# Loading and splitting the second half of an FFN's weights in nine small pieces during its first round

### Which function is being tuned?

```python
h = layernorm(x) * (1 + ca) + sa
x = x + ga * attention(h, Wqvk, Wo)              # causal, 16 heads, softmax
h = layernorm(x) * (1 + cb) + sb
logits = h @ gate_w.T                            # experts 4 to 7 masked out
cw = top-2 of softmax(logits), normalised, spread over the experts
t = silu(einsum('td,edh->teh', h, w1)) * einsum('td,edh->teh', h, w3)
y = einsum('teh,ehd->ted', t, w2)                # 704 hidden per expert
x = x + gb * einsum('te,ted->td', cw, y)
```

### What was edited?

The first half of the weights (two of the four open experts) comes as before, in six pieces through the four slots. The second half comes in nine pieces of four, four and three units of each weight, all through the space of `yT`, which the first round does not use before its end. Each late piece is loaded once the one before it is split. The first unit and the transposed shares wait for the six early pieces only; a unit of the first round that needs a late piece waits for that piece, and the first write to `yT` waits for all fifteen. The order tables of all engines are new. On GpSimd six pieces instead of four now stand before the first mask (`mk.0.0`), and all fifteen pieces still stand before the first `hl.0.0`. TensorE's table has 72 `warm` steps instead of 52, and all of a fourth batch's scores (`sc.3.2`, `sc.3.3`, `pk.3.1`) now stand ahead of or beside the first `g.0.0`; on VectorE the last four `mx` of that batch stand before the first router step.

```diff
-    PIECES = [(name, half, part) for half in range(OPEN // 2) for name in ("w1", "w3", "w2") for part in range(2)]
+    EARLY = [(name, first, n) for name in ("w1", "w3", "w2") for first, n in ((0, FULL + 1), (FULL + 1, FULL))]
+    LATE = [(name, UP + first, n) for first, n in ((0, 4), (4, 4), (8, 3)) for name in ("w1", "w3", "w2")]
+    PIECES = EARLY + LATE
...
         def piece(i):
-            name, half, part = PIECES[i]
-            first, n = (half * UP + part * (FULL + 1)), (FULL + 1, FULL)[part]
+            name, first, n = PIECES[i]
             hi, lo = (w[:, first:first + n, :].rearrange("p u f -> p (u f)") for w in W_CUTS[name])
-            return raw[:, i % 4, 0:n * P], hi, lo
+            return (raw[:, i % 4, 0:n * P] if i < len(EARLY) else yT[:, 0:n * P]), hi, lo
...
+        def cuts_of(name, n):
+
+            return 1 + max(i for i, (w, first, k) in enumerate(PIECES) if w == name and first <= n)
...
             def load_piece(i):
-                if i >= 4:
+                if i > len(EARLY):
+                    sp.wait_ge(w_cut, i)
+                elif i == len(EARLY):
+                    sp.wait_ge(w_cut, len(EARLY))
+                elif i >= 4:
                     sp.wait_ge(w_cut, i - 3)
...
                 elif kind == "g":
...
                     if n == 0:
                         pe.wait_ge(h2_lo_ready, 2 * p + 2)
-                        pe.wait_ge(w_cut, len(PIECES))
+                        pe.wait_ge(w_cut, len(EARLY))
+                    if p == 0 and n >= UP:
+                        pe.wait_ge(w_cut, cuts_of("w1", n))
...
                 elif kind == "yT":
                     dve.wait_ge(down_done, (b + 1) * UNITS)
+                    if b == 0:
+                        dve.wait_ge(w_cut, len(PIECES))
```

The steps `u` and `d` get the same wait for w3 and w2, and `sh.0` waits for the six early pieces. The order tables around the first unit, on TensorE:

```diff
-        "ex.2.0@05 pk.2.1@2 aT.1@7 warm.50@3 ex.2.1@03 qk.4@2 wo.1@5 sc.3.0@06 sc.3.1@24 wg.2.0@0 h2T.1@1 warm.51@6 "
-        "ex.2.2@26 lg.0@0 pk.3.0@1 g.0.0@5 g.0.1@0 ex.2.3@26 g.0.2@4 sp.4@16 sh.0@3 wg.2.1@5 bc.0.0@0 v.3@1 ex.3.0@26 "
+        "sc.3.0@13 v.2@5 pk.2.1@0 bk.1@6 xnT.4@5 warm.51@0 warm.52@0 warm.53@0 warm.54@0 warm.55@0 warm.56@0 "
+        "warm.57@0 sc.3.1@05 aT.1@2 warm.58@7 warm.59@7 wo.1@7 qk.4@4 ex.2.0@02 warm.60@7 warm.61@7 warm.62@7 "
+        "warm.63@7 warm.64@7 pk.3.0@7 ex.2.1@05 warm.65@4 warm.66@4 warm.67@4 warm.68@4 sc.3.2@02 warm.69@4 sc.3.3@46 "
+        "wg.2.0@0 h2T.1@1 warm.70@2 warm.71@2 ex.2.2@24 lg.0@0 pk.3.1@1 g.0.0@6 g.0.1@7 ex.2.3@24 g.0.2@0 sp.4@13 "
```

More of the change, by code:

```diff
@@ L8 @@
     "SP":
-        "load.0 load.1 load.2 load.3 load.4 load.5 load.6 load.7 load.8 load.9 load.10 load.11 store.0 store.1 "
-        "store.2 store.3 ",
+        "load.0 load.1 load.2 load.3 load.4 load.5 load.6 load.7 load.8 load.9 load.10 load.11 load.12 load.13 "
+        "load.14 store.0 store.1 store.2 store.3 ",
     "POOL":
[14 rows of a table removed]
-    "ACT":
[26 rows of a table removed]
[15 rows of a table added]
+    "ACT":
[26 rows of a table added]
     "PE":
         "gw.0@0 cT.0@1 md.0@7 me.0@6 warm.0@0 warm.1@0 warm.2@0 xnT.0@7 warm.3@0 warm.4@0 v.0@0 warm.5@1 warm.6@1 "
[40 rows of a table removed]
[42 rows of a table added]
     "DVE":
[1 row of a table removed]
[1 row of a table added]
         "mx.0.1 mx.0.2 mx.0.3 qklo.1 qm.0.0 mx.0.4 mx.0.5 mx.0.6 mx.0.7 qm.0.1 qklo.2 mx.1.0 mx.1.1 mx.1.2 mx.1.3 "
[21 rows of a table removed]
[21 rows of a table added]
 }
@@ L393, in piece, with runs_of @@
         def piece(i):
-            name, half, part = PIECES[i]
-            first, n = (half * UP + part * (FULL + 1)), (FULL + 1, FULL)[part]
+            name, first, n = PIECES[i]
             hi, lo = (w[:, first:first + n, :].rearrange("p u f -> p (u f)") for w in W_CUTS[name])
-            return raw[:, i % 4, 0:n * P], hi, lo
+            return (raw[:, i % 4, 0:n * P] if i < len(EARLY) else yT[:, 0:n * P]), hi, lo
+        def runs_of(i):
+            _, first, n = PIECES[i]
+            runs = []
+            for u in range(first, first + n):
+                e, k = 2 * (u // UP), u % UP
+                if k < FULL:
+                    new = [(e, k * P, P)]
+                elif k == FULL:
+                    new = [(e, FULL * P, HALF), (e + 1, FULL * P, HALF)]
+                else:
+                    new = [(e + 1, (k - FULL - 1) * P, P)]
+                for expert, row, rows in new:
+                    whole = rows == P and runs and runs[-1][3] % P == 0
+                    if whole and runs[-1][1] == expert and runs[-1][2] + runs[-1][3] == row:
+                        runs[-1][3] += rows
+                    else:
+                        at = runs[-1][0] + runs[-1][3] if runs else 0
+                        runs.append([at, expert, row, rows])
+            return runs
+        def cuts_of(name, n):
+            return 1 + max(i for i, (w, first, k) in enumerate(PIECES) if w == name and first <= n)
         block = ctx.enter_context(nc.Block())
@@ L408, in load_piece @@
             def load_piece(i):
-                name, half, part = PIECES[i]
-                e, to, s = 2 * half, raw[:, i % 4, :], w_in[i]
-                if i >= 4:
-                    sp.wait_ge(w_cut, i - 3)
-                if name == "w2":
-                    rows = to.rearrange("p (u f) -> p u f", f=D)
-                    if part == 0:
-                        sp.dma_start(rows[:, 0:FULL, :],
-                                     w2[e, 0:FULL * P, :].rearrange("(u p) d -> p u d", p=P)).then_inc(s, 16)
-                        sp.dma_start(rows[0:HALF, FULL, :], w2[e, FULL * P:HID, :]).then_inc(s, 16)
-                        sp.dma_start(rows[HALF:P, FULL, :], w2[e + 1, FULL * P:HID, :]).then_inc(s, 16)
-                    else:
-                        sp.dma_start(rows[:, 0:FULL, :],
-                                     w2[e + 1, 0:FULL * P, :].rearrange("(u p) d -> p u d", p=P)).then_inc(s, 16)
-                else:
-                    w = {"w1": w1, "w3": w3}[name]
-                    if part == 0:
-                        sp.dma_start(to[:, 0:HID], w[e, :, :]).then_inc(s, 16)
-                        sp.dma_start(to[:, HID:FIRST], w[e + 1, :, FULL * P:HID]).then_inc(s, 16)
-                    else:
-                        sp.dma_start(to[:, 0:SECOND], w[e + 1, :, 0:FULL * P]).then_inc(s, 16)
+                name, to, s = PIECES[i][0], piece(i)[0], w_in[i]
+                if i > len(EARLY):
[3 more added lines that the diff above has]
+                elif i >= 4:
+                    sp.wait_ge(w_cut, i - 3)
+                for at, e, row, rows in runs_of(i):
+                    if name != "w2":
+                        w = {"w1": w1, "w3": w3}[name]
+                        sp.dma_start(to[:, at:at + rows], w[e, :, row:row + rows]).then_inc(s, 16)
+                    elif rows == HALF:
+                        part, unit = at % P, at - at % P
+                        sp.dma_start(to[part:part + HALF, unit:unit + P], w2[e, row:row + HALF, :]).then_inc(s, 16)
+                    else:
+                        sp.dma_start(to[:, at:at + rows].rearrange("p (u f) -> p u f", f=D),
+                                     w2[e, row:row + rows, :].rearrange("(u p) d -> p u d", p=P)).then_inc(s, 16)
             sp.dma_start(x_sb[:, 0:PTILES, :],
@@ L443, in _ @@
             sp.wait_ge(out_sent, 16 * NPAIR)
-        def piece_in(i):
-            name, _, part = PIECES[i]
-            return 16 * (1 if part else 3 if name == "w2" else 2)
         @block.gpsimd
@@ L667, in _ @@
                     src, hi, _ = piece(b)
-                    act.wait_ge(w_in[b], piece_in(b))
+                    act.wait_ge(w_in[b], 16 * len(runs_of(b)))
                     copied(hi, src).then_inc(w_cut_hi, 1)
@@ L923, in _ @@
                     dst, done = free(*step)
+                    if p == 0 and n >= UP:
+                        pe.wait_ge(w_cut, cuts_of("w3", n))
                     s = expert_slot(n)
@@ L934, in _ @@
                     pe.wait_ge(hid_cut, at + 1)
+                    if p == 0 and n >= UP:
+                        pe.wait_ge(w_cut, cuts_of("w2", n))
                     if n == 0 and p:
```

### What did one profiled run look like?

The page is one execution under the profiler, slowest core; times in us unless marked ns, Lnnn a source line. Parts: engine busy times, 40 slices in busy tenths (PEclk is TensorE's granted clock), DMA queues, the critical chain, the costliest instruction groups (busy, mean ns, idle before and its releaser), DMA issues.

```text
span 360.9 us, 7184 instructions
## 1 busy us (share of the span) xinstructions
PE 329.1 (91%) x2402; PEld 243.2 (67%) x2402; DVE 271.5 (75%) x908; ACT 223.7 (62%) x375; POOL 255.7 (71%) x251
## 2 busy tenths in 40 slices
PE   2887799978899999899999999899999999999994
PEld 2564566655677776576867676676778777787782
DVE  5989767578497999594997968796947846775672
ACT  2653767758956638559566577675765566555661
POOL 8999759573697748537596767477588489578672
PEclk9989869999999999999999999999999999999999
DMA  8222400000000000000100000000100000100000
GB/s 244 105 83 79 135 30 3 2 3 0 2 0 2 4 0 2 0 3 0 31 3 0 3 1 2 0 3 3 29 2 0 2 1 0 30 2 0 0 2 29
DMA packets 9355, 7.54 MB, mean 21 GB/s; under 512 B 988, under 2 KB 8168, under 8 KB 9320
## 3 DMA queue, kind: packets, MB, share of 16 engines
q1 hardware_dynamic: 9152, 6.69, 6.2%
q10 hardware_dynamic: 168, 0.40, 0.3%
HBM read 6.04 MB, written 1.05 MB: 20 GB/s over the span
## 4 chain that ended last, share of the span: by engine, by line
PE 67%; DVE 19%; POOL 5%; issue 4%; ACT 3%; DMA 1%; POOLq 0%; SPq 0%; ACTq 0%; DVEq 0%
PE ps L707 16%; PE ps L709 14%; PE ps L708 14%; DVE ps L1106 6%; PE ps L852 3%; PE ps L813 3%; POOL hid_lo L452 2%; PE ps L836 2%; DVE work L1165 2%; PE ps L825 2%; PE ps L866 2%; PE ps L719 2%; DVE peak L1106 2%; PE ps L799 2%; PE ps L856 1%
## 5 line engine op out<-in xcount | busy, mean ns | idle before, releaser
L452 POOL TENSOR_TENSOR hid_lo<-work,hid_hi 128x512 fp32r<-128x512 f32 x88 | 112.7, 1292 | 48.3 <-ACT hid_hi L581 48.0
L1106 DVE CUSTOM_DVE_ANT_0 ps<-ps,causal 128x256 f32<-128x256 f32 (+1 forms) x256 | 82.2, 393 | 12.6 <-PE ps L813 12.4
L1154 DVE SCALAR_TENSOR_TENSOR work<-work,ps 128x512 f32<-128x512 f32 x88 | 59.2, 683 | 31.4 <-ACT work L687 31.3
L687 ACT ACTIVATE work<-ps 128x512 f32<-128x512 f32 x88 | 52.4, 595 | 45.4 <-PE ps L709 43.8
L1165 DVE TENSOR_TENSOR work<-work,ps 128x512 f32<-128x512 f32 x88 | 59.5, 684 | 14.5 <-PE ps L709 6.4
L581 ACT ACTIVATE hid_hi<-work 128x512 fp32r<-128x512 f32 x88 | 55.2, 631 | 22.8 <-DVE work L1165 15.5
L642 ACT ACTIVATE probs<-ps 128x768 f32<-128x768 f32 x64 | 48.7, 808 | 15.7 <-PE ps L836 15.5
L538 POOL TENSOR_SCALAR_AFFINE_SELECT probs<-probs 128x1024 f32<-128x1024 f32 x32 | 35.3, 1103 | 15.1 <-ACT probs L642 14.8
L707 PE MATMUL ps<-hid_hi,w_hi 128*128 128x512 f32 x88 | 38.3, 435 | 1.4 <-POOL hid_lo L452 1.3
L707 PE MATMUL ps<-h_hi,w_hi 128*128 128x512 f32 x96 | 39.4, 410 | 0.0
L709 PE MATMUL ps<-h_hi,w_lo 128*128 128x512 f32 x96 | 37.8, 394 | 0.0
(11 more groups left out here) (153 smaller groups left out, 630.0 us busy)
## 6 DMA issues: line engine op xcount, KB each, us to landing
work<-in_L_ffn_w_dram SPq DMA_DIRECT2D x8, 320.0 KB, 3.3
work<-in_L_ffn_w_dram SPq DMA_DIRECT2D x4, 352.0 KB, 4.1
out_dram<-x_sb SPq DMA_DIRECT2D x4, 256.0 KB, 2.3
x_sb<-in_L_attn_h_dram SPq DMA_DIRECT2D x1, 768.0 KB, 6.7
oT<-in_L_wmod_dram ACTq DMA_DIRECT2D x1, 384.0 KB, 4.8
x_sb<-in_L_attn_h_dram SPq DMA_DIRECT2D x1, 256.0 KB, 2.8
work<-in_L_ffn_w_dram SPq DMA_DIRECT2D x8, 32.0 KB, 3.0
wqvk_sb<-in_L_attn_Wqvk_dram SPq DMA_DIRECT2D x1, 192.0 KB, 4.7
```

The source lines that it names most:

```text
L452: return nc.gpsimd.tensor_tensor(out, value, hi.bitcast(fp32), ALU.subtract)
L687: nc.scalar.activation(ring[:, at % RING, :], src, ACT.Tanh, scale=0.5).then_inc(tanh_done, 1)
L1106: ins = nc.vector.tensor_tensor_reduce(out=scores, in0=scores, in1=mask, scale=1.0, scalar=LOWEST, op0=ALU.add, op1=ALU.max, accum_out=top ...
L1154: nc.vector.scalar_tensor_tensor(out=slot, in0=slot, scalar=1.0, in1=banks_of(("g", p, n)), op0=ALU.add, op1=ALU.mult).then_inc(read[place ...
```

### What were the times without the change?

| | |
|---|---|
| time, median of 3 runs | 364.16 us (363.38 to 364.33) |
| profiled execution, its own time | 362.64 us |
| its span | 360.9 us |
| mean granted TensorE clock | 0.979 |
| TensorE matmul busy | 329.1 us (91%) |
| VectorE / ScalarE / GpSimd busy | 271.5 / 223.7 / 255.7 us |
| chain of waits, by engine | TensorE 67%, VectorE 19%, GpSimd 5%, ScalarE 3% |

### What was predicted before the run?

It took TensorE as the limit from the first FFN unit on, so only earlier losses count. Clock gain -3.4 us plus 1.4 us not made up before the first mask gave -2.0 us: 362.1 us, between 357.5 and 366.5.

### What happened to the run time?

New time over old: 1.0178, so slower.

The changed kernel takes 371.37 us (median; 368.14 to 371.98), the kernel before 364.25 us beside it: 1.0178 times as long, interval 1.0124 to 1.0231. The ratios here leave out executions more than 1.5% above the fastest of their kernel, the medians do not, so the two can differ a little. The profiled execution of the changed kernel took 368.14 us, the shortest of its times, and its span is 366.4 us; the profiled pair thus differs by 366.4 - 360.9 = 5.5 us, less than the medians.

What follows compares the result with a forecast made beforehand.

Steps and rivals of the forecast that it cites:

- the frame of the forecast: From the first FFN unit (84.4 us) on, TensorE is the limit; only what it loses before can change the time.
- no FFN unit would wait for a late piece: Nine late pieces stand spread from the first mask to the first round, so no FFN unit should wait.
- splitting would cost about the same: On GpSimd: twelve pieces make 20.5 us; fifteen smaller ones will take about 21 us.
- The hoped-for gain: With half the weights later, the masks and the attention behind them meet fewer pieces; no separate size given.
- the clock term: TensorE, 45 to 54 us: 72 fillers instead of 52 hold full speed instead of 0.62, giving back 3.4 us.
- the forecast of -2.0 us: Whole kernel: -3.4 us from the clock plus 1.4 us not made up before the first mask.
- 1.4 us for more splits before the first mask: GpSimd: two more pieces before the first mask, 3.4 us; an estimated 1.4 us of it not made up.
- The strongest way to the other side: First FFN unit waits for four extra score reductions, fillers pure delay: about 5 us less clock's return, 366 us; slower 0.30.

Runs made afterwards that it cites:

- the first kernel with the new pieces in the old orders: Changed kernel with the old order tables, late copies and splits put at even distances into them, 52 fillers: 1.0130 (1.0062 to 1.0198) against the kernel before, 369.7 us.

### Why was the prediction wrong?

**The main cause.** The new order tables, and not the new pieces by themselves, made the kernel slower. With the fifteen pieces in the old orders the kernel took 1.0013 times the time before (0.9976 to 1.0050), and its first FFN unit started at 84.71 us, against 84.36 us before. With the old twelve pieces in the new orders it took 1.0067 (1.0018 to 1.0115), and the first unit started at 90.70 us. The changed kernel, with both, took 1.0178 (1.0124 to 1.0231), its first unit at 92.65 us. The two shares make 0.8 of the 1.8 per cent; the other one per cent appeared only with both together, and its cause stays open.

**That only time ahead of the first FFN unit counts** was the frame of the forecast. In the measured pair that unit came 8.3 us later, and the span grew by 5.5 us: 2.8 us came back behind it, presumably because more attention work had been done earlier. As a rule the frame did not hold. With the new pieces in the old orders the first unit was 0.35 us later and the profiled span 3.4 us longer (364.3 against 360.9 us), with a clock of 0.52 from 81 to 90 us.

**That no FFN unit would wait for a late piece, and that splitting would cost about the same** was right: the pieces alone show no cost, and GpSimd is busy 256.1 us against 255.7. The hoped-for gain, masks that meet fewer splits, did not show either (1.0013).

**The step that failed first is the clock term.** The forecast took 3.4 us back, from a clock of 0.62 between 45 and 54 us to 1.00, because 20 more fillers would hold it. It became 0.81 there, and it fell earlier: from 0.81 to 0.60 between 18 and 27 us, and from 0.94 to 0.69 between 27 and 36 us. Counted over 18 to 54 us the share not granted went from 6.8 to 8.6 us: 1.8 us lost where 3.4 were to be won, 5.2 of the 7.5 us by which the forecast of -2.0 us missed the profiled 5.5. The fillers could not hold it there: four of them stand between 45 and 54 us in both kernels, and 21 instead of 5 behind 72 us, where the clock was 1.00 before the change too.

**A term was missing.** Of the 8.3 us ahead of the first unit, 4.9 us were lost behind the first batch's division (3.4 us late), with the clock at 1.00 in every window from 54 to 99 us. Less the 2.8 us that came back, 2.1 us remain for which the sum had nothing; it named them only as a way to the other side.

Full speed is 2.4 GHz and the lower level 1.2 GHz; a mean between them is a stretch with both. The Trainium skill says on the page "TensorE: Matmul & The Clock Gate" (section "What's actually happening") that the clock is gated by how busy TensorE has lately been. By that rule idle time ahead of a stretch counts, not how many fillers the tables hold. The changed kernel goes that way: TensorE stood idle 1.98 us at 17.5 us (0.83 before), and 0.60 followed (0.81 before). The other traces do not follow the length of that gap: 0.59 followed 0.84 us in the first kernel with the new pieces in the old orders, and 0.81 followed 1.23 us in the kernel with sixteen fillers fewer.

**What made that idle time** was a step of the order that the forecast had costed only as work, with 1.4 us for more splits before the first mask. Two splits now follow each other on GpSimd. VectorE's operation on 8 x 128 numbers, which takes 0.28 us when it is not held up, lasted 3.30 us before and 5.06 us after; it ended 0.14 us behind the second split, and TensorE's products behind it started at 19.47 instead of 18.59 us. With the second split moved back behind two short steps it lasted 3.59 us, the clock from 18 to 27 us was 0.81, and the first batch was divided at 54.16 us, as before the change (54.15; 57.52 with it). The time was then 1.0100 (1.0066 to 1.0133), not clear of the changed kernel's interval; with the old order of all engines up to the second batch's scores it was 1.0068 (1.0037 to 1.0100), clear of it. So about one of the 1.8 per cent went with the head.

That the hold-up made the low clock is not shown. The three kernels with the two splits in a row had 0.60, 0.68 and 0.59 from 18 to 27 us. Of the seven without, five had 0.72 to 0.81, but two had 0.59 and 0.62, with head orders that gave 0.81 in other kernels. Which execution was profiled can matter as much here as the moved step.

The Trainium skill, "SBUF — State Buffer", section "SBUF: two separate sides", says that VectorE and GpSimd share a port pair under an exclusive lock, which a VectorE operation with two SBUF inputs also needs against a GpSimd operation that reads SBUF. The trace agrees in kind: the held operation has two such inputs, and its end follows the end of a split, by 0.14 to 0.15 us, in each trace with the hold-up.

The step does not always cost time. Put into the kernel before by itself it gave 0.9994 (0.9950 to 1.0039), though half of its twelve executions took over 367 us, against two of 23 without it. And with the new orders and the old pieces the first maximum was as late (27.15 against 27.00 us), yet the first batch was divided at 54.49 us in the profiled execution, where the clock stood at 0.94, 1.00 and 1.00 from 27 to 54 us. The late start can be made up; in the changed kernel's profile a low clock followed it, and it was not.

**The strongest way to the other side** was put at 366 us: the first unit waits for the fourth batch's scores, and the fillers are pure delay. The direction was this one, its mechanism only in part, and the measured 371.37 us lie 5 us beyond it. With sixteen of the fillers out, the first unit came at 92.08 instead of 90.60 us, and the clock from 81 to 90 us was 0.65 instead of 1.00; so these sixteen, at least, fill time in which TensorE would have waited.

**What stays open.** With the head put right, the first unit is still 6.2 us late (90.60 us) and the kernel 0.7 to 1.0% slower. The later orders are the likely cause, since the pieces by themselves show no cost, but it is not shown: no single step of them was isolated, and putting the old orders back from the second batch's sums on, with fewer fillers, gave 1.0097 (1.0060 to 1.0134) and a first unit at 89.92 us. The clock was 0.71 from 81 to 90 us in that run, which may hide what the order gave back. A kernel that puts these orders back and holds the clock there was not tried. Nor is it known why the same head went with one per cent more in the changed kernel and not with the old pieces; the changed kernel was not timed again beside these runs.

### What carries over to other kernels?

When a change comes with new order tables, test the change and the orders apart before giving either a price: here the part that the change is named after was neutral by itself. A step moved by two places on one engine can hold up a tiny operation on another. What that costs could not be read from one profile each, as the TensorE clock behind it differed from one execution of a program to the next; take more than one profile before you put a low clock down to a step. Count the fillers in the window whose clock they are to hold, and do not take fillers for waste, or for a guarantee of the clock, without a run that takes some of them out.

### What did the runs show of the hardware that I had not expected?

- One VectorE operation on 8 x 128 numbers took 0.28, 3.30, 3.59 or 5.06 us beside GpSimd's work. The longest goes with two splits in a row, but the same GpSimd order gave both 3.30 and 0.28 us. It stayed held over several GpSimd operations in a row: in the changed kernel it began at 14.35 us, and a cast, a low part and two splits ran before it ended at 19.41 us.
- The same program keeps or loses the clock from one execution to the next. With the new orders and the old pieces the mean granted clock of ten executions lay between 0.963 and 0.988, and the spans with it: 372.4 us at 0.963, 362.4 us at 0.987.
